# h W kept on chip and summed directly, head 0's high half on VectorE, W times a on TensorE

**Profile.** The page is one execution under the profiler, slowest core; times in us unless marked ns, Lnnn a source line. Parts: engine busy times, 40 slices in busy tenths (PEclk is TensorE's granted clock), DMA queues, the critical chain, the costliest instruction groups (busy, mean ns, idle before and its releaser), DMA issues.

```text
span 469.6 us, 9252 instructions
## 1 busy us (share of the span) xinstructions
PE 451.7 (96%) x3978; PEld 396.8 (85%) x3978; DVE 374.9 (80%) x444; ACT 404.4 (86%) x339; POOL 1.0 (0%) x7
## 2 busy tenths in 40 slices
PE   6997896999999999999999999999999999999995
PEld 5646785889898898989898989899898989898984
DVE  6967979897979888887878787979888787878232
ACT  3948999998999999999999999999999999999200
POOL 0000000000000000000000000000000000000000
PEclk9889899999999999999999999999999999999999
DMA  8434219898988969798898887886959799868400
GB/s 292 179 156 206 90 35 170 204 160 190 176 191 158 225 124 188 172 178 195 156 190 167 187 175 180 169 213 136 220 129 194 184 161 181 178 97 163 91 13 11
DMA packets 197175, 76.12 MB, mean 162 GB/s; under 512 B 188160, under 2 KB 194304, under 8 KB 194576
## 3 DMA queue, kind: packets, MB, share of 16 engines
q1 hardware_dynamic: 197136, 75.55, 74.4%
HBM read 26.21 MB, written 2.13 MB: 60 GB/s over the span
## 4 chain that ended last, share of the span: by engine, by line
PE 85%; ACT 8%; DMA 3%; DVE 2%; SPq 1%; issue 1%
PE u_ps L303 22%; PE u_ps L304 22%; PE u_ps L305 22%; PE f_ps L317 9%; PE tp L285 7%; ACT e L438 3%; ACT e L422 2%; PE tp L258 2%; DMA wt<-rows 1%; DMA dst_rows<-dst_dram 1%; ACT wt L397 1%; ACT rows L454 1%; DVE stats L530 1%; DMA wt<-in_x_dram 1%; SPq L195 1%; ACT wt L446 1%
## 5 line engine op out<-in xcount | busy, mean ns | idle before, releaser
L303 PE MATMUL u_ps<-wt,h_hi 128*128 128x256 f16 x1024 | 279.8, 273 | 4.5 <-DMA wt<-rows 4.5
L304 PE MATMUL u_ps<-wt,h_hi 128*128 128x256 f16 x1024 | 279.8, 273 | 0.0
L305 PE MATMUL u_ps<-wt,h_lo 128*128 128x256 f16 x1024 | 279.7, 273 | 0.0
L607 DVE CUSTOM_DVE_ANT_0 e<-e,adj_sb 128x2048 f32<-128x2048 f32 x64 | 146.2, 2284 | 13.1 <-ACT e L422 13.1
L623 DVE SCALAR_TENSOR_TENSOR rows<-e,rows 128x2048 f16<-128x2048 f32 x45 | 103.1, 2292 | 40.2 <-ACT rows L454 39.9
L438 ACT ACTIVATE e<-e,neg_max 128x2048 f32<-128x2048 f32 x64 | 127.5, 1992 | 0.0
L422 ACT ACTIVATE e<-dst_rows,src_col 128x2048 f32<-128x2048 f32 x63 | 125.6, 1994 | 1.2 <-DMA dst_rows<-dst_dram 1.2
L303 PEld LDWEIGHTS u_ps<-wt,h_hi 128*128 128x128 f16 x1024 | 100.4, 98 | 16.9 <-issue 5.1
L305 PEld LDWEIGHTS u_ps<-wt,h_lo 128*128 128x128 f16 x1024 | 100.4, 98 | 11.9
L304 PEld LDWEIGHTS u_ps<-wt,h_hi 128*128 128x128 f16 x1024 | 100.4, 98 | 11.8
L454 ACT ACTIVATE rows<-e 128x2048 f16<-128x2048 f32 x45 | 86.0, 1911 | 1.7 <-DVE w L638 0.3
(11 more groups left out here) (60 smaller groups left out, 112.3 us busy)
## 6 DMA issues: line engine op xcount, KB each, us to landing
adj_sb<-in_adj_dram SPq DMA_DIRECT2D x16, 1024.0 KB, 5.7
dst_rows<-dst_dram SPq DMA_DIRECT2D x3, 1024.0 KB, 6.3
x_out<-in_x_dram SPq DMA_DIRECT2D x16, 128.0 KB, 2.9
out_dram<-x_out SPq DMA_DIRECT2D x16, 128.0 KB, 1.8
wt<-in_x_dram SPq DMA_DIRECT2D x3, 512.0 KB, 6.3
wt<-rows SPq DMA_TRANSPOSE x90, 4.5
rows<-in_L_gnn_W_dram SPq DMA_DIRECT2D x2, 512.0 KB, 9.6
wt<-in_L_gnn_a_dram SPq DMA_DIRECT2D x1, 1024.0 KB, 10.1
```

Source lines behind the costliest of these rows:

```text
L303: pe.matmul(u_ps[:, p, f, :], h_parts[0], w_parts[0], start=(c == 0), stop=False)
L304: pe.matmul(u_ps[:, p, f, :], h_parts[0], w_parts[1], start=False, stop=False)
L305: last = pe.matmul(u_ps[:, p, f, :], h_parts[1], w_parts[0], start=False, stop=(c == TILES - 1))
L607: nc.vector.tensor_tensor_reduce(e[:, h, :], e[:, h, :], adj_sb[:, t % 2, :], -1.0, FLT_MAX, ALU.add, ALU.min, neg_max[:, h:h + 1]).then_i ...
```

**Starting point.**

| what | value |
| --- | --- |
| time, median of 3 (lowest to highest) | 472.8 us (472.31 to 473.69) |
| the profiled execution: its time, its span | 471.52 us, 469.6 us |
| mean granted clock of TensorE | 0.985 of full speed |
| busy: TensorE, ScalarE, VectorE | 451.7, 404.4, 374.9 us |
| transfers: share of the 16 engines, q1 | 74.4% |
| chain that ended last: TensorE, ScalarE, DMA, VectorE | 85%, 8%, 3%, 2% |
| last pass of the weighted sums starts at | 463.1 us |

**Task.**

```python
h = maximum(layernorm(x), 0)                     # x: 2048 x 256
ht = (h @ W).reshape(N, 4, 256).transpose(1, 0, 2)   # W: 256 x 1024, 4 heads
src = einsum('hnd,hd->hn', ht, a[:, :256, 0])
dst = einsum('hnd,hd->hn', ht, a[:, 256:, 0])
e = leaky_relu(src[:, :, None] + dst[:, None, :], 0.01) + adj[None]
att = softmax(e, axis=-1)                        # adj: 2048 x 2048
out = x + einsum('hij,hjd->hid', att, ht).mean(axis=0)
```

**Change tried.** The set-up now computes ht = h W for all 16 tiles of nodes in three f16 passes (12 matmuls of 512 columns a tile of nodes), splits each 128x1024 result into two f16 parts and keeps them. In the tile loop, each head is summed directly from the turned weights and ht, again with 192 matmuls of 256 columns per tile; u, its split and the final products are gone. `wt` has one buffer per head. Head 0's high half, `hi_rows`, moves from ScalarE to VectorE. In tile 0 heads 0 to 2 are turned by DMA as in the others. W times a is done by TensorE, W's high half is made by GpSimd, and all four dst rows are spread through DRAM.

```diff
-        h_hi = sb("h_hi", [P, TILES, F], F16)
-        h_lo = sb("h_lo", [P, TILES, F], F16)
-        w16 = sb("w16", [P, 2, KC, HEADS * D], F16)
+        ht = sb("ht", [P, 2, TILES, HEADS * D], F16)
-        wt = sb("wt", [P, 2, 2, HEADS, TILES, P], F16)
-        rows16 = sb("rows16", [P, 3, 2, N], F16)
-        u16 = sb("u16", [P, 2, KC, HEADS * P], F16)
+        wt = sb("wt", [P, HEADS, 2, TILES, P], F16)
+        rows16 = sb("rows16", [P, TURNED, 2, N], F16)
...
             def turn(t, h):
-                wait(sp, u_done, sums_before(t - 2, h // 2) + 1)
+                wait(sp, sums_done, heads_before(t - 1, h) + 1)
...
             for k in range(1, BATCHES):
+                if k == BATCHES - 1:
+                    for f in range(KC):
+                        sp.dma_start(w_sb[:, f, :], W_k[:, f, :]).then_inc(w_in[f], 16)
...
-            for h in range(1, HEADS):
+            for h in range(HEADS):
                 sp.dma_start(dst_rows[:, h, :], dst_dram[h:h + 1, :].to_broadcast([P, N])).then_inc(dst_spread[h], 16)
...
+            pool.wait_ge(scale_step, 4)
+            nc.gpsimd.tensor_scalar(w16[:, 0], w_sb, w_scale[:, 0:1], None, ALU.mult).then_inc(w_hi_ready, 1)
...
+            def h_times_w(t):
+                batch, at = t // LB, t % LB * P
+                wait(pe, lo_of_group, t - 1)
+                for y, z in ((0, 0), (1, 0), (0, 1)):
...
+                    for k in range(KC):
+                        for b in range(2):
+                            last = pe.matmul(tp[:, t % 2, BANK * b:BANK * (b + 1)], hT16(batch, y)[:, k, at:at + P],
+                                             w16[:, z, k, BANK * b:BANK * (b + 1)],
+                                             start=(y == z == k == 0), stop=(z == 1 and k == KC - 1))
+                last.then_inc(group_in_tp, 1)
...
+            def weighted_sum(t, h):
                 if t == 0:
+                    pe.wait_ge(src_ready, 1)
+                else:
+                    pe.wait_ge(acc_step, heads_before(t - 1, h) + 1)
+                if h < TURNED:
+                    pe.wait_ge(turned[h], TURN_INC * (t + 1))
+                for c in range(TILES):
...
+                    for w_part, ht_part in ((0, 0), (0, 1), (1, 0)):
+                        last = pe.matmul(f_ps[:, h, 0:D], weights(t, h)[:, w_part, c, :],
+                                         ht[:, ht_part, c, h * D:(h + 1) * D],
...
+                last.then_inc(sums_done, 1)
...
             pe.wait_ge(ident_ready, 1)
-            stay_busy(48, idle_ps)
+            stay_busy(44)
+            transpose_w(0)
+            transpose_w(1)
+            transpose_a()
             transpose_h(0)
-            stay_busy(12, idle_ps)
+            pe.wait_ge(w_max_ready, 1)
+            pe.matmul(w_max_ps, w_max[:, :].to_broadcast([P, P]), ident[:, :], start=True,
+                      stop=True).then_inc(w_max_spread, 1)
+            pe.wait_ge(scale_step, 1)
+            stay_busy(10)
+            w_times_a()
             transpose_h(1)
-            stay_busy(20, idle_ps)
+            h_times_w(0)
             transpose_h(2)
...
+            rows_product(0)
+            rows_product(1)
             transpose_h(3)
...
+            h_times_w(1)
+            rows_product(2)
+            rows_product(3)
+            h_times_w(2)
+            transpose_src()
+            for t in range(3, TILES):
+                h_times_w(t)
+            for t in range(TILES):
+                weighted_sum(t, 0)
+                transpose_head(t)
+                for h in range(1, HEADS):
+                    weighted_sum(t, h)
...
+            def hi_ht(t):
+                act.wait_ge(group_in_tp, t + 1)
+                nc.scalar.activation(ht[:, 0, t, :], tp[:, t % 2, :], ACT.Copy, scale=HT_SCALE).then_inc(hi_of_group, 1)
...
+            hi_ht(2)
+            hi_ht(3)
+            leaky(0, 0)
+            hi_ht(4)
             leaky(0, 1)
+            hi_ht(5)
             exp(0, 0)
+            hi_ht(6)
             leaky(0, 2)
+            hi_ht(7)
+            hi_rows(0, 0)
...
+            hi_ht(14)
+            hi_ht(15)
             leaky(1, 0)
             exp(0, 3)
             for t in range(1, TILES):
                 leaky(t, 1)
                 exp(t, 0)
-                hi_rows(t, 0)
...
-                hi_u(t - 1, 0)
...
-                hi_u(t - 1, 1)
...
+            def lo_ht(t):
+                dve.wait_ge(hi_of_group, t + 1)
+                nc.vector.scalar_tensor_tensor(ht[:, 1, t, :], tp[:, t % 2, :], HT_SCALE, ht[:, 0, t, :], ALU.mult,
+                                               ALU.subtract).then_inc(lo_of_group, 1)
...
             for t in range(1, TILES):
                 scores(t, 1)
+                hi_rows(t, 0)
                 lo_rows(t, 0)
+                lo_head(t - 1)
                 if t > 1:
...
+                    output(t - 2, 3)
                 scores(t, 2)
...
                 lo_rows(t, 1)
...
-                lo_u(t - 1, 0)
+                output(t - 1, 0)
                 scores(t, 3)
                 lo_rows(t, 2)
...
+                output(t - 1, 1)
                 if t + 1 < TILES:
                     scores(t + 1, 0)
-                lo_u(t - 1, 1)
                 invert_sums(t)
...
+                output(t - 1, 2)
```

More of the change, by code:

```diff
@@ L20 @@
 W_SCALE = 2.0 ** 14
-U_SCALE = 1.0 / (H_SCALE * W_SCALE)
+HT_SCALE = 2.0 ** -19
+SUM_SCALE = H_SCALE * HT_SCALE * W_SCALE
 W_RANGE = 2.0 ** 14
@@ L41, in gat_layer @@
     assert HEADS == 4 and KC == 2 and D == F and N == 2048
[L43 to L53, removed]
     ctx = ExitStack()
@@ L90, in gat_layer @@
         shift = sb("shift", [P, TILES], F32)
[L92 to L99, removed]
@@ L111, in gat_layer @@
+        rows_ps = [f_ps[0:2 * HEADS, 2 + k, :] for k in range(2)]
+        aT_ps = f_ps[:, 2, 0:4 * HEADS]
+        w_max_ps = f_ps[:, 3, 0:P]
+        wa_ps = f_ps[:, 3, P:P + KC * 2 * HEADS].rearrange("p (k c) -> p k c", k=KC)
+        idle_ps = f_ps[:, 3, BANK // 2:BANK]
         x_batch_in = [sem(f"x_batch_in{k}") for k in range(BATCHES)]
@@ L127, in gat_layer @@
         hT_ready = sem("hT_ready")
-        h_hi_ready = sem("h_hi_ready")
-        h_split = sem("h_split")
+        hT_hi_ready = sem("hT_hi_ready")
+        hT_split = sem("hT_split")
+        wT_in_psum = sem("wT_in_psum")
+        wT_ready = sem("wT_ready")
+        aT_in_psum = sem("aT_in_psum")
+        aT_ready = sem("aT_ready")
+        wa_in_psum = sem("wa_in_psum")
         wa_ready = sem("wa_ready")
@@ L165, in wait, with heads_before, weights, group @@
                 eng.wait_ge(s, count)
[L167 to L172, removed]
+        def heads_before(t, h):
+            return HEADS * t + h
+        def weights(t, h):
+            return wt[:, h]
+        def group(t, half):
+            return TILES + 2 * t + half
+        def half_head(t, part, half):
+            return weights(t, HEADS - 1)[:, part, HALF * half:HALF * (half + 1)].rearrange("p c i -> p (c i)")
+        def hT16(k, part):
+            return (hT16_soon if k < 2 else hT16_late)[:, k % 2, part]
         x_t = x.rearrange("(t p) f -> p t f", p=P)
@@ L224, in _ @@
                     load_x(t)
+                if t == 0:
+                    sp.wait_ge(group_in_tp, TILES)
+                    load_adj(1)
                 turn(t, 2)
@@ L238, in _, with transpose_w @@
                                     base=0, pattern=[[-1, P]], channel_multiplier=1).then_inc(ident_ready, 1)
-            pool.wait_ge(ident_ready, 1)
-            nc.gpsimd.tensor_copy(pick[:, :], ident[0:2 * HEADS, HEADS:HEADS + 1].to_broadcast(
-                [2 * HEADS, P])).then_inc(pick_ready, 1)
+            pool.wait_ge(scale_step, 4)
+            nc.gpsimd.tensor_scalar(w16[:, 0], w_sb, w_scale[:, 0:1], None, ALU.mult).then_inc(w_hi_ready, 1)
         @block.tensor
         def _(pe):
+            def transpose_w(half):
+                for k in range(KC):
+                    pe.wait_ge(w_in[k], 16)
+                for q in range(HEADS * half, HEADS * (half + 1)):
+                    for k in range(KC):
+                        last = pe.transpose(tp[:, half, F * (q % HEADS) + P * k:F * (q % HEADS) + P * (k + 1)],
+                                            w_sb[:, k, q * P:(q + 1) * P], ident[:, :])
+                last.then_inc(wT_in_psum, 1)
@@ new lines, in transpose_a, with w_times_a @@
+            def transpose_a():
+                pe.wait_ge(a_in, 16)
+                pe.transpose(aT_ps, a_rows[:, :], ident[0:4 * HEADS, 0:4 * HEADS]).then_inc(aT_in_psum, 1)
+            def w_times_a():
+                pe.wait_ge(wT_ready, 2)
+                pe.wait_ge(aT_ready, 1)
+                for k in range(KC):
+                    for h in range(HEADS):
+                        for c in range(KC):
+                            last = pe.matmul(wa_ps[:, k, h:2 * HEADS:HEADS], wT[:, KC * h + c, P * k:P * (k + 1)],
```

(260 more changed lines are left out.)

208 lines of the change are left out of this document (50 added, 158 removed).

**After the run.** The edit saved 2.9% of the run time.

The kernel takes 459.2 us (median of 4 runs, 458.4 to 460.4) against 472.6 before (4 runs); the ratio is 0.971, 95% interval 0.968 to 0.974. It is faster, by 13.4 us, but not by the 31 that were forecast, and it lies above the stated range of 433 to 456.

A forecast was written before the change was run, and what follows sets the result against it. TensorE was taken to bound the tile loop. First sum at 77 us plus 16 x 22.4 gives 435.4; plus 3 for the last output and store and 3.2 from span to measured time: 442 us, range 433 to 456.

The forecast's parts named there:

- The period of the tile loop: Tile loop: without 24 final products TensorE still sets the period, 22.4 us instead of 25, ScalarE and VectorE below it.
- 3.2 us from span to measured time: Last term of the forecast sum: 3.2 us added to get from the profiled span to the measured time.
- when the set-up releases the sums: Set-up: spread rows at about 43 us, then about 32 us of ScalarE's queue; first sum at about 77, 27 later.
- The strongest way to the other side: Tile loop: with one `wt` buffer, transfers of 21 us a tile miss 22.4; period 25, total 483 us; held unlikely.

**Why the kernel became faster by 13 us, and not by 31.**

**The main cause of the measured outcome.** TensorE sets the pace of the tile loop before and after the change, and the change takes 24 final products (matmuls of 0.109 us) out of each tile: 2.62 us a tile. Over the 14 steps from tile 1 to tile 15 (read between the transposes of head 3, which each tile has once) that is 36.7 us, and with a longer first step of the kernel before (26.64 us) the loop lost 38.0. What follows tile 15's transposes lost 6.1 more. Against this, the set-up now computes and splits h W, and tile 1's transposes come 32.6 us later. That leaves 11.5 us, by which the span of the profiled executions fell (469.6 to 458.1); the medians fell by 13.4.

**The period of the tile loop, right in its mechanism.** The forecast said that TensorE bounds the loop, that 24 final products per tile go, and that ScalarE and VectorE would both fit below the new period. It is 22.71 us instead of 25.33, and TensorE never pauses in it; ScalarE is busy 21.3 us a tile and VectorE 21.1, where 20.7 and 21.1 were forecast. The removed products alone would not have brought it. With the final products of the kernel before cut from 24 to 8 per tile, the period fell only from 25.33 to 24.12, where ScalarE was full (99.6 of 100 us), though TensorE's work had fallen to 23.58. With the change in place and only head 0's high half back on ScalarE, the period was 23.16, again with ScalarE full, and the kernel took 467.5 us instead of 459.2. So removing the splits of u and moving one scaling of 1.9 us to VectorE, where it takes 1.22, are what let the removed products count: without the move, 8.3 of the 13.4 us would be lost.

**The period, mis-sized by 0.3 us.** The forecast took the work of one tile, 232 instructions, to last 25.0 us, because a window of 25.0 us held 232 records. The true period, between the same transposes in two tiles, was 25.33, or 0.109 us each. At that pitch the 208 that are left take 22.71 and not 22.4. Over 16 tiles that is 5 of the missing 17 us. Against it, 3.2 us from span to measured time was too much. It was the difference of the median before (472.8) and the span of another execution (469.6); within one execution it was 1.9 before and 1.8 after (459.9 - 458.1).

**The step that failed: when the set-up releases the sums.** The forecast put the first scores at 43 us and the first sum at 77. They came at 56.8 and 92.0. The stretch between them was sized well, 34 forecast and 35.3 measured, and for the reason given: ScalarE's queue of splits and score operations was busy 25.6 of the 27.3 us up to 84.1, behind which TensorE's last three blocks of h W follow. It was the time before the scores that was 14 us too short, for these reasons:

- GpSimd's scaling of W (5.44 us) was taken as a price for its own result alone. But VectorE's small addition, due at 19.5 us, ended only as GpSimd did, 3.65 us late, while the layer norm's statistics, which VectorE computed beside the same scaling, ran at their usual length. With the scaling on VectorE the addition took 0.18 us, W times a began 3.6 us sooner, and the kernel took 455.1 us. The Trainium skill ("Advanced Engine Details and Errata", VectorE Performance Modes) says that GpSimd shares VectorE's second SBUF port and that its instructions and two-port VectorE instructions can block each other; and the Trainium skill's "VectorE: DVE Perf Modes" (Mode 2×_2P) names TENSOR_SCALAR as an operation of the two-port kind. This trace agrees: the addition, a TENSOR_SCALAR, was held (3.82 us for 0.17) and the statistics were not (1.39 us for four, 1.40 for the four ahead of them, with GpSimd idle). That the port is the reason is not shown by a run of its own; that the scaling on GpSimd is the cause is.
- The clock was not in the sum. After TensorE had stood from 18.5 to 24.7 us, its granted clock was 0.50, which is 1.2 GHz of 2.4, and W times a took 6.96 us. With idle matmuls in that pause it took 4.01, and the kernel 455.9 us. The Trainium skill ("TensorE: Matmul & The Clock Gate", Why this matters for your kernels) says that idle gaps between bursts of matmuls bring the engine back to half clock; the trace agrees, with 0.50 behind a pause of 6.2 us. With both mended, the scaling on VectorE and idle matmuls in the shorter pause that is left, W times a took 3.70 us, the first sum came at 84.4 us, and the kernel took 453.0.
- Of the 15 us by which the first sum was late, 7.4 are left even then: 6.1 before the first scores (49.1 instead of 43) and 1.3 behind them. In the chain of waits the time up to the first scores is TensorE's order: W times a, two blocks of h W and all row products, one behind the other, and then two more blocks of h W, because ScalarE's queue holds the split of the fourth block ahead of the first scores. W times a alone is 3.7 us at full clock, which the forecast left out altogether. An order with all row products ahead of the blocks was not tried, so how much of the rest an order could save stays open.

**What the set-up's 32.6 us are.** The first sum itself comes 42.5 us later (92.04 instead of 49.53). Of these, 9.9 come back by tile 1's transposes, which stood 37.9 us behind the first sum before and stand 28.0 behind it now. With h W in one pass instead of three, which takes two thirds of these products away, the first sum came only 8.7 us sooner (451.7 us in all). Between the first scores and the first sum the 16 blocks' splits and tile 0's scores stand in the queues of ScalarE and VectorE. The products are one part of the price, and the queues of the two other engines another.

**The strongest way to the other side** was the single buffer of the turned weights: a head's DMA transposes must wait for the sum of the tile before, and if the transfers then did not fit, the period would stay at 25 us. It did not come: no transfer is in the chain of waits from the first sum on, and the period is TensorE's. But the transfers have little left. Their share over nine periods is 0.97, or 22.0 us in each 22.71, where the forecast counted 21.

**What to carry to other kernels.**

Before counting what a removed piece of work is worth, find the next limit: multiply each engine's busy share in a steady stretch by the period. Here ScalarE's load lay 1.2 us below TensorE's, less than the 2.62 us to be saved, so the saving needed a second move to arrive. Measure a period between two equal marks of the chain, not by counting instructions in a window. Price a new set-up as a chain of waits, engine by engine: a 5 us operation on GpSimd can hold a 0.2 us operation on VectorE, that one a queue on ScalarE, and the pause costs TensorE its clock.

**What the runs showed of the hardware.**

- A VectorE addition of 128x4 f32 lasted 3.82 us beside a 5.44 us GpSimd scaling (0.17 us without it), while four BATCH_NORM_STATS2 of 128x256 beside the same scaling took 1.39 us (1.40 for the four ahead of them, with GpSimd idle). The same scaling of 128x2048 f32 to f16 takes 1.28 us on VectorE.
- TensorE's clock fell once without a long pause: with the gap filled, TensorE stood for no more than 0.5 us from 16.1 to 30 us, and the granted clock was 1.00 from 20 to 25 us and 0.68 from 25 to 30. W times a, 32 matmuls of 2 columns, had run from 23.5 to 27.5. Why it fell is not shown.
- ScalarE can be full to 99.6% and set a period of 23.16 us while TensorE shows 98.8% busy in the same stretch: at such shares only the chain tells who leads.
